# First projection weights from an array of their own, an early exponential, eleven warm-up matmuls and two value tiles ahead of the first scores, in an eight-core attention and mixture-of-experts layer

## The chip, the cores and the metric

The kernel runs as one program on the 8 cores of one Trainium2 chip, four cores on each of two dies. The metric is the device time of one execution in microseconds (us), that of the slowest core. A core has five engines that work side by side and wait for each other by semaphores: TensorE (PE in the profile; PEld is its weight load), VectorE (DVE), ScalarE (ACT), GpSimd (POOL) and SyncE (SP). Here SP only starts DMA transfers, and its rows are those of the queue, SPq. ACT starts two transfers too (ACTq).

## The reference, cut to what matters

`x` has 4 batches of 1024 tokens and 128 features; all arithmetic is float32.

```python
q = einsum('bse,hde->bhsd', x, Wq) + bq      # 16 heads of 64
k = einsum('bse,hde->bhsd', x, Wk) + bk
v = einsum('bse,hde->bhsd', x, Wv) + bv
scores = where(causal, -inf, q @ k.T / 8)
z = (softmax(scores) / 8) @ v                # per head
x = layernorm(x + z.reshape(b, s, h * dh) @ proj)
x = layernorm(x + ffn(x))                    # 16 experts, 2 per token by a softmax gate, and shared ones
```

`z` is reshaped without moving the head axis back, so half of the heads of one batch give half of the rows of its output.

## The kernel before, in words

Each core takes one batch and 8 of its 16 heads, so 512 of the 1024 output rows: nothing is exchanged between cores. The heads go in 4 pairs (n = 0 to 3); a pair has 8 query tiles of 128 rows, and each tile and head is one turn, so there are 64 turns, numbered `turn = 2 * g + h`, with g the running tile. Turn by turn, PE makes the scores of one tile and head (L442 for the first four tiles, L504 from turn 8 on) and adds the mask (L508); DVE takes the negated row maximum (L812); ACT takes the exponential (L712); DVE takes the reciprocal of the row sum (L817); POOL scales the probabilities (L338). Four turns later PE transposes them (L522), and eight turns after the first of its group it multiplies them with the values (L540). The order on each engine is written out by hand, as a loop over turns in each engine's block; the scores of a turn wait for the exponential of two turns before.

Precision: each operand of a projection is split into a high and a low part (tile `split`), and three products of the parts make one float32 product. So, before anything else, the inputs must be split. At the start the program runs like this.

- SP starts the loads in order: the first head pair's q and k weights (`w_qk`, columns 0 to 127 of each, 128 KB, in pieces of 512 bytes; semaphore `w0_in`), the second half of x (`x_in1`), the value weights (`w_v`, `wv_in`), the value bias, the other q and k weights, the output projection, the token rows, the gate and down weights. ACT starts the first half of x (`x_in0`) and the biases.
- DVE clears a tile of zeros. PE multiplies it by itself `WARM_UP` times (L448) into bank `ps_z`, which nobody reads.
- ACT takes the high part of the first weights (L749, two copies, for q and k) and of the two halves of x (L754). DVE takes the low parts (L942, L949). POOL splits the value weights (L361 high, L363 low; semaphore `wv_split`), then the other q and k weights (L367, L370, L376).
- PE projects q and k of pair 0, a half of the tokens at a time (`project_first`, L458 and L463, 6 matmuls per half). ACT and DVE take the result out as a high and a low part (L703, L796; jobs j = 0 to 3, two per half; each one of DVE's counts `m_freed`).
- After the job j = 1, SP starts copies within the core that put q and k of the pair into the stacked form for 128 rows of contraction (`stack`, L296 and L298: 4 copies for the first half of the tokens, 8 for the second, 2 MB in all). From turn 8 on (the constant `DIRECT` is 4 tiles) the scores read these stacked copies, so that turn 8 waits for all 12. The first 8 turns read q and k as they come out of the projection.
- The values of the 8 token tiles (`values(t)`, three matmuls each, L442, into `ps_z` for even and `ps_m` for odd t) are made in turns 0, 1, 2, 3, 4, 5, 5 and 6, after the scores of the turn; DVE adds the bias (L808). The first one waits for `wv_split`.

The line of the turn loop on PE that makes them is

```python
for use in M_AT[turn]:
    shared(use)
```

After the last turn come the experts: PE's matmuls L442, L609 and L626, ACT's L742, DVE's L910 and L917.

Of the kernel before, what the change touches and what calls it, by code (L numbers as in the profile page):

```python
# [21 lines left out]
ACT = mybir.ActivationFunctionType  # L22
# [3 lines left out]
P = 128  # L26
# [27 lines left out]
LAST_TURN = TURNS + T_LAG  # L54
WGU_STEPS = [STEPS - QT + k for k in (-1, 0, 0, 1, 2, 3, 4, 5, 6)]
V_TURNS = [0, 1, 2, 3, 4, 5, 5, 6]
WARM_UP = 8
QK_TURNS = [[7, 9, 11, 15]] + [[3, 7, 13, 15]] * (NPAIR - 2)
OUT_TURN = [2 * QT * (n + 1) + 11 for n in range(NPAIR - 1)]
XT_TURN = [min(turn + 6, TURNS - 1) for turn in OUT_TURN]  # L60
# [58 lines left out]
def layer(nc, d, out):  # L119
    with ExitStack() as ctx:  # L120
        def sb(name, shape, dt=F32):
            return ctx.enter_context(nc.sbuf_tensor(name, shape, dt))
# [9 lines left out]
        xraw = raw[:, 0:S]  # L132
        wqk_raw = raw[:, S:S + 2 * HCOLS].rearrange("p (w c) -> p w c", w=2)
        wv_raw = raw[:, S + 2 * HCOLS:S + 3 * HCOLS]
        split = sb("split", [P, 2 * (S + 3 * HCOLS)], F32R)
        xs = split[:, 0:2 * S].rearrange("p (i t) -> p i t", i=2)
        wqk = split[:, 2 * S:2 * S + 4 * HCOLS].rearrange("p (w i c) -> p w i c", w=2, i=2)
# [134 lines left out]
        with nc.Block() as block:  # L272
            @block.sync
            def _(sp):

                sp.dma_start(wqk_raw[:, :, 0:P], d["w_qk"][:, :, 0:P]).then_inc(w0_in, 16)
                sp.dma_start(xraw[:, BANK:S], d["xT"][:, BANK:S]).then_inc(x_in1, 16)
                sp.dma_start(wv_raw[:, :], d["w_v"]).then_inc(wv_in, 16)
                sp.dma_start(bv[:, :], d["b_v"]).then_inc(bv_in, 16)
                sp.dma_start(wqk_raw[:, :, P:HCOLS], d["w_qk"][:, :, P:HCOLS]).then_inc(wqk_in, 16)  # L280
                sp.dma_start(pw[:, :, :], d["proj"]).then_inc(pw_in, 16)
                sp.dma_start(x_tok[:, :, :], d["x_tok"].rearrange("(n p) e -> p n e", p=P)).then_inc(late_in, 16)
                sp.dma_start(gw[:, :], d["gate_w"]).then_inc(late_in, 16)
                sp.dma_start(wd[:, 0:ROUTED, :], d["w_down"]).then_inc(late_in, 16)
                sp.dma_start(wd[:, ROUTED, :], d["ws_down"]).then_inc(late_in, 16)

                def stack(n, chunk):

                    sp.wait_ge(m_freed, M_OF["qk", n, 2 * chunk + 1] + 1)
                    cols = slice(chunk * BANK, (chunk + 1) * BANK)  # L290
                    for h in range(2):
                        own = slice(h * DH, (h + 1) * DH)
                        for half in range(2):
                            to = slice(half * DH, (half + 1) * DH)
                            if n > 0 or chunk > 0:
                                sp.dma_start(q2[n % 2][to, h, :, cols].bitcast(F32), qk[own, :, 0, cols].bitcast(F32)  # L296
                                             ).then_inc(stacked[chunk], 16)
                            sp.dma_start(k2[n % 2][to, h, cols].bitcast(F32), qk[own, half, 1, cols].bitcast(F32)  # L298
                                         ).then_inc(stacked[chunk], 16)

                stack(0, 0)
                stack(0, 1)

                sp.wait_ge(wv_split, 1)
                sp.wait_ge(wqk_split, 1)
                sp.wait_ge(lo_split, 4)
                for i in range(2):
                    sp.dma_start(wgu_raw[:, i, 0:ROUTED, :], d["w_gate_up"][i]).then_inc(wgu_in, 16)
                    sp.dma_start(wgu_raw[:, i, ROUTED, :], d["ws_gate_up"][i]).then_inc(wgu_in, 16)
                stack(1, 0)  # L310
                stack(1, 1)
                for n in range(NPAIR):

                    sp.wait_ge(z_done, (n + 1) * MT)
                    if n > 0:
                        sp.wait_ge(m_filled, M_OF["out", n - 1] + 1)
                    for head in range(2):
                        for odd in range(2):
                            sp.dma_start(zs[odd * DH:(odd + 1) * DH, :, head, :],  # L320
                                         zt[head * DH:(head + 1) * DH, odd * BANK:(odd + 1) * BANK]
                                         .rearrange("p (q r) -> p q r", r=DH)).then_inc(z_moved, 16)
                    if n + 2 < NPAIR:
                        stack(n + 2, 0)
                        stack(n + 2, 1)
                for t in range(NPAIR):
                    sp.wait_ge(ob_done, t + 1)
                    sp.dma_start(out[t * P:(t + 1) * P, :], ob[:, t, :]).then_inc(stored, 16)
                sp.wait_ge(stored, NPAIR * 16)
# [108 lines left out]
            def _(pe):  # L438
# [138 lines left out]
                def shared(use):  # L577

                    if use[0] != "v":
                        pe.wait_ge(m_freed, M_OF[use])  # L580
                    elif use[1] >= 2:
                        pe.wait_ge(m_freed, M_OF[use] - 1)
                    {"qk": project, "v": values, "out": project_out, "xT": transpose_rows, "logits": logits,
                     "wT": transpose_weights}[use[0]](*use[1:])
# [46 lines left out]
                warm_up()  # L631
                for chunk in range(2):
                    project_first(chunk)
                for turn in range(LAST_TURN):
                    if turn < TURNS:
                        scores(*divmod(turn, 2))
                    if turn >= T_LAG:
                        transposes(*divmod(turn - T_LAG, 2))
                    for gm, part in V_AT.get(turn, ()):
                        weighted_values(gm, part)  # L640
                    for use in M_AT[turn]:
                        shared(use)
                    if turn in FFN_TURNS:
                        gate_up(FFN_TURNS.index(turn))
                for part in range(V_PARTS):
# [47 lines left out]
            def _(act):  # L693
# [50 lines left out]
                act.dma_start(xraw[:, 0:BANK], d["xT"][:, 0:BANK]).then_inc(x_in0, 16)  # L744
                act.dma_start(bqk[:, :, :], d["b_qk"]).then_inc(bias_in, 16)

                act.wait_ge(w0_in, 16)
                for which, scale in ((0, SCALE), (1, 1.0)):
                    nc.scalar.activation(wqk[:, which, 0, 0:P], wqk_raw[:, which, 0:P], ACT.Copy,  # L749
                                         scale=scale).then_inc(hi_split, 1)  # L750
                for chunk, x_in in enumerate((x_in0, x_in1)):
                    cols = slice(chunk * BANK, (chunk + 1) * BANK)
# [37 lines left out]
            def _(dve):  # L790
# [148 lines left out]
                dve.wait_ge(w0_in, 16)  # L939
                for which, scale in ((0, SCALE), (1, 1.0)):  # L940
                    dve.wait_ge(hi_split, which + 1)
                    nc.vector.scalar_tensor_tensor(out=wqk[:, which, 1, 0:P], in0=wqk_raw[:, which, 0:P], scalar=scale,  # L942
                                                   in1=wqk[:, which, 0, 0:P].bitcast(F32), op0=ALU.mult,
                                                   op1=ALU.subtract).then_inc(lo_split, 1)
                for chunk, x_in in enumerate((x_in0, x_in1)):
# [114 lines left out]
```

## Time and profile before

| | us |
|---|---|
| three runs | 202.08, 201.55, 200.14 |
| median of the runs | 201.55 |
| profiled execution: span of its slowest core (core 4) | 200.2 |
| spans of its eight cores | 197.2 to 200.2 |
| PE busy on core 4 | 184.0 (92% of the span) |
| DVE, ACT, POOL busy | 118.9, 106.0, 81.0 |

The span runs from a core's first instruction to its last; the profiled execution's time beyond its span is not shown apart. [...] A row of a timeline gives the start in us from the span's start, how long it lasted, the engine, the line and operation, the tiles as output<-inputs, how many instructions were merged, and in brackets the idle time of the engine just before and what ended it.

### The profile page before, as it was taken

How to read it: one execution, taken by the hardware profiler on the slowest of the kernel's cores; microseconds unless marked ns; L12 is line 12 of the kernel's file. 1: busy time of each engine (PE TensorE's matmuls, PEld its weight loads, DVE VectorE, ACT ScalarE, POOL GpSimd, SP SyncE). 2: the span in 40 equal slices, each digit the busy share in tenths (PEclk: the TensorE clock that was granted, in tenths of full speed). 3: DMA queues.
4: the chain of work that ended last, by engine and by line, in shares of the span. 5: the costliest groups of instructions: out<-in, count | busy, mean ns of one | idle time of the engine just before them, and what ended most of it. 6: DMA issues, size and time to landing. Idle time of an engine off the chain costs nothing.

```text
span 200.2 us, 4499 instructions; the slowest of 8 cores (197.2 to 200.2 us)
## 1 busy us (share of the span) xinstructions
PE 184.0 (92%) x1228; PEld 132.8 (66%) x1228; DVE 118.9 (59%) x316; ACT 106.0 (53%) x242; POOL 81.0 (40%) x120
## 2 busy tenths in 40 slices
PE   6399999999999999999999999989989999977790
PEld 2175667676756867675786766658657778978580
DVE  0438877855547568563756957476871436426663
ACT  0543467777646766775667666455786322063200
POOL 4483424345353442513255286986782000100032
PEclk9999999999999999999999999999999999996997
DMA  4879970861926940291693039160000032000010
GB/s 118 231 245 202 224 225 10 177 141 35 224 60 106 216 101 3 50 226 43 116 221 89 0 65 227 25 108 3 2 0 0 3 58 51 2 0 0 0 29 26
DMA packets 18583, 18.32 MB, mean 92 GB/s; under 512 B 9984, under 2 KB 11904, under 8 KB 18560
## 3 DMA queue, kind: packets, MB, share of 16 engines
q1 hardware_dynamic: 18272, 17.77, 39.0%
q10 hardware_dynamic: 288, 0.27, 0.4%
q8 instruction: 11, 0.18, 0.4%
q14 instruction: 12, 0.10, 0.2%
HBM read 4.14 MB, written 0.26 MB: 22 GB/s over the span
## 4 chain that ended last, share of the span: by engine, by line
PE 85%; issue 4%; DVE 3%; ACT 3%; DMA 2%; POOL 0%; SPq 0%; POOLq 0%; DVEq 0%; ACTq 0%
PE ps_s L504 19%; PE ps_z L540 19%; PE ps_t L522 16%; PE ps_s L442 9%; PE ps_m L442 6%; PE ps_t L626 4%; PE ps_m L552 4%; PE ps_s L508 2%; DMA raw<-xT 2%; PE ps_z L442 1%; PE ps_s L458 1%; PE ps_s L609 1%; PE ps_t L458 1%; PE ps_z L609 1%; ACT bv L742 1%
## 5 line engine op out<-in xcount | busy, mean ns | idle before, releaser
L338 POOL TENSOR_SCALAR probs<-probs,rinv 128x128 f32<-128x128 f32 (+7 forms) x64 | 47.7, 746 | 66.5 <-DVE rinv L817 66.5
L812 DVE TENSOR_REDUCE negmax<-ps_s 128x1 f32<-128x128 f32 (+7 forms) x64 | 48.4, 755 | 33.2 <-PE ps_s L508 32.8
L712 ACT ACTIVATE probs<-ps_s,negmax 128x128 f32<-128x128 f32 (+7 forms) x64 | 47.6, 743 | 24.2 <-DVE negmax L812 23.4
L504 PE MATMUL ps_s<-k,q 128*128 128x512 f32 (+3 forms) x176 | 45.4, 369 | 0.9 <-ACT probs L712 0.7
L522 PE MATMUL ps_t<-ident,probs 128*128 128x128 f32 x288 | 42.8, 275 | 0.8 <-ACT pt L688 0.6
L540 PE MATMUL ps_z<-pt,v 128*64 128x256 f32 (+1 forms) x320 | 40.2, 371 | 0.6 <-DVE pt L690 0.4
L504 PEld LDWEIGHTS ps_s<-k,q 128*128 128x128 f32 x176 | 28.5, 189 | 14.2 <-issue 11.4
L688 ACT COPY pt<-ps_t 128x512 f32<-128x512 f32 (+3 forms) x48 | 25.5, 531 | 22.8 <-PE ps_t L522 22.6
L522 PEld LDWEIGHTS ps_t<-ident,probs 128*128 128x128 f32 x288 | 30.8, 141 | 2.0 <-issue 1.5
L690 DVE COPY pt<-ps_t 128x128 f32<-128x128 f32 (+3 forms) x48 | 23.3, 485 | 8.4 <-PE ps_t L522 8.3
L540 PEld LDWEIGHTS ps_z<-pt,v 128*64 128x64 f32 x320 | 19.9, 136 | 12.4 <-issue 6.8
L442 PE MATMUL ps_s<-xn,split 128*128 128x256 f32 x108 | 17.3, 310 | 2.3 <-DVE probs L910 2.3
L409 POOL TENSOR_TENSOR veps<-mv,epst 128x1 f32<-128x1 f32 x8 | 1.5, 190 | 42.0 <-DVE mv L829 21.1
L442 PEld LDWEIGHTS ps_s<-xn,split 128*128 128x128 f32 x108 | 15.0, 208 | 3.5 <-issue 2.8
L442 PE MATMUL ps_m<-split 128*128 128x512 f32 x48 | 15.2, 424 | 0.0
L508 PE MATMUL ps_s<-maskb,identb 128*128 128x128 bf16 x64 | 14.7, 230 | 0.0
L508 PEld LDWEIGHTS ps_s<-maskb,identb 128*128 128x128 bf16 x64 | 6.1, 95 | 10.5 <-issue 9.1
L712 ACT ACTIVATION_READ_ACCUMULATOR probs<-ps_s,negmax 128x1 f32 x64 | 12.5, 195 | 0.0
L817 DVE RECIPROCAL rinv<-rowsum 128x1 f32<-128x1 f32 x64 | 9.8, 153 | 0.0
L742 ACT ACTIVATE bv<-ps_s 128x256 f32<-128x256 f32 x12 | 4.6, 384 | 8.8 <-PE ps_s L442 8.3
L442 PEld LDWEIGHTS ps_m<-split 128*128 128x128 f32 x48 | 7.9, 190 | 1.8 <-issue 1.2
L910 DVE TENSOR_TENSOR raw<-bv,ps_s 128x256 f32<-128x256 f32 x6 | 2.5, 421 | 9.6 <-ACT bv L742 9.6
(116 smaller groups left out, 187.9 us busy)
## 6 DMA issues: line engine op xcount, KB each, us to landing
q<-qk SPq DMA_DIRECT2D x28, 256.0 KB, 3.8
k<-qk SPq DMA_DIRECT2D x32, 128.0 KB, 3.6
zs<-zt SPq DMA_DIRECT2D x16, 128.0 KB, 3.0
raw<-w_gate_up SPq DMA_DIRECT2D x2, 512.0 KB, 5.6
pw<-proj SPq DMA_DIRECT2D x1, 512.0 KB, 8.4
wd<-w_down SPq DMA_DIRECT2D x1, 512.0 KB, 7.9
raw<-w_qk SPq DMA_DIRECT2D x1, 384.0 KB, 7.4
raw<-xT ACTq DMA_DIRECT2D x1, 256.0 KB, 2.8
```

The lines of the kernel that those rows point to most:

```text
L338: nc.gpsimd.tensor_scalar(row, row, rinv[:, h, g % RING:g % RING + 1], SCALE, ALU.mult, ALU.mult).then_inc(probs_done, 1)
L442: last = nc.tensor.matmul(bank, a[x], b[y], start=i == 0, stop=i == 2 and not open_end)
L504: nc.tensor.matmul(score_cols(g, h)[:, c0:c1], q2[n % 2][:, h, i, tile], k2[n % 2][:, h, c0:c1], start=i == 0, stop=i == 1 and c1 < w)
L508: nc.tensor.matmul(score_cols(g, h)[:, w - P:w], identb[:, :], maskb[:, :], start=False, stop=True).then_inc(scores_done, 1)
L522: last = nc.tensor.transpose(ps_t[:, u % 2, (kt - k0) * P:(kt - k0 + 1) * P], probs[:, h, g % RING, kt * P:(kt + 1) * P], ident[:, :])
L540: last = nc.tensor.matmul(ps_z[h * DH:(h + 1) * DH, i0 * P:2 * P], v[:, kt, cols], pt[:, h, gm % 2, kt, i0:2, :].rearrange("p i q -> p (i ...
L552: last = nc.tensor.matmul(ps_m[:, 0:E], zs[:, q].rearrange("p h r -> p (h r)"), pw[:, q, :], start=q == 0, stop=q == HP - 1)
L688: nc.scalar.copy(dst, src).then_inc(evac_act, 1)
L690: nc.vector.tensor_copy(dst, src).then_inc(evac_dve, 1)
L712: nc.scalar.activation(probs[:, h, g % RING, 0:w], score_cols(g, h), ACT.Exp, bias=negmax[:, h, g % RING:g % RING + 1], accum_out=rowsum[: ...
L812: nc.vector.tensor_reduce(negmax[:, h, g % RING:g % RING + 1], score_cols(g, h), AX.X, ALU.max, negate=True).then_inc(max_done, 1)
L817: nc.vector.reciprocal(rinv[:, h, g % RING:g % RING + 1], rowsum[:, h, g % RING:g % RING + 1]).then_inc(rinv_done, 1)
```

## The change: what it does

Four edits, all at the start of the program.

1. The first pair's q and k weights come from an input array of their own (`w_first`, [128, 2, 128], laid out so that a partition's kilobyte is in one piece) into a tile of their own (`w0_raw`; the order below drops the number and prints `w_raw`). It is still the first transfer on SP's queue, and of the same 128 KB. ACT's and DVE's splits read that tile.
2. ACT runs an exponential on two columns of the zeros, after DVE has cleared them, ahead of its wait for the weights.
3. `WARM_UP` goes from 8 to 11.
4. The values of token tiles 0 and 1 are made between `project_first` and turn 0, and no longer in turns 0 and 1.

```diff
-WARM_UP = 8
+WARM_UP = 11
+EARLY_VALUES = 2
+EARLY = [("v", t) for t in range(EARLY_VALUES)]
...
+        w0_raw = sb("w0_raw", [P, 2, P])
+        warm = sb("warm", [P, 2])
...
-                sp.dma_start(wqk_raw[:, :, 0:P], d["w_qk"][:, :, 0:P]).then_inc(w0_in, 16)
+                sp.dma_start(w0_raw[:, :, :], d["w_first"]).then_inc(w0_in, 16)
...
                 warm_up()
                 for chunk in range(2):
                     project_first(chunk)
+                for t in range(EARLY_VALUES):
+                    values(t)
                 for turn in range(LAST_TURN):
...
                     for use in M_AT[turn]:
-                        shared(use)
+                        if use not in EARLY:
+                            shared(use)
...
+                act.wait_ge(zeroed, 1)
+                nc.scalar.activation(warm[:, :], zeros[:, 0:2], ACT.Exp)
+
                 act.wait_ge(w0_in, 16)
                 for which, scale in ((0, SCALE), (1, 1.0)):
-                    nc.scalar.activation(wqk[:, which, 0, 0:P], wqk_raw[:, which, 0:P], ACT.Copy,
+                    nc.scalar.activation(wqk[:, which, 0, 0:P], w0_raw[:, which, :], ACT.Copy,
                                          scale=scale).then_inc(hi_split, 1)
...
-                    nc.vector.scalar_tensor_tensor(out=wqk[:, which, 1, 0:P], in0=wqk_raw[:, which, 0:P], scalar=scale,
+                    nc.vector.scalar_tensor_tensor(out=wqk[:, which, 1, 0:P], in0=w0_raw[:, which, :], scalar=scale,
...
+            "w_first": qk_w[:, half, 0:P].transpose(2, 0, 1),
```

PE, from the warm-up to the scores of turn 2, before (`ps_s<-qk` are scores, `ps_s<-maskb,identb` their mask, `ps_z<-split` and `ps_m<-split` values; `ps_s<-split` and `ps_t<-split` are the first projection):

```order
L448 MATMUL ps_z<-zeros 128x512 x8
L458 MATMUL ps_s<-split 128x512 x4
L463 MATMUL ps_s<-split 128x512 x2
L458 MATMUL ps_t<-split 128x512 x4
L463 MATMUL ps_t<-split 128x512 x2
L442 MATMUL ps_s<-qk 128x128 x3
L508 MATMUL ps_s<-maskb,identb 128x128
L442 MATMUL ps_z<-split 128x512 x3
L442 MATMUL ps_s<-qk 128x128 x3
L508 MATMUL ps_s<-maskb,identb 128x128
L442 MATMUL ps_m<-split 128x512 x3
L442 MATMUL ps_s<-qk 128x256 x3
```

The same stretch of PE with the change, where the lines have moved by four:

```order
L452 MATMUL ps_z<-zeros 128x512 x11
L462 MATMUL ps_s<-split 128x512 x4
L467 MATMUL ps_s<-split 128x512 x2
L462 MATMUL ps_t<-split 128x512 x4
L467 MATMUL ps_t<-split 128x512 x2
L446 MATMUL ps_z<-split 128x512 x3
L446 MATMUL ps_m<-split 128x512 x3
L446 MATMUL ps_s<-qk 128x128 x3
L512 MATMUL ps_s<-maskb,identb 128x128
L446 MATMUL ps_s<-qk 128x128 x3
L512 MATMUL ps_s<-maskb,identb 128x128
L446 MATMUL ps_s<-qk 128x256 x3
```

Both value tiles now stand ahead of both first scores, so that `wv_split` is waited for before turn 0; from turn 2 on nothing has moved.

ACT at its start, with the change (before, the row with `warm` is not there and the third row reads `raw`):

```order
L751 DMA raw<-xT 128x512
L752 DMA bqk<-b_qk 128x8
L755 ACTIVATE warm<-zeros 128x2
L759 ACTIVATE split<-w_raw 128x128 x2
L764 ACTIVATE split<-raw 128x512 x2
```

The exponential is now the first activation of the program. DVE's, POOL's and SP's orders are the same as before, but for the tile that DVE's first split reads and the array that SP's first transfer reads.

## Rows read from the trace of the kernel before

**Rows 1.** Spans of cores 4 and 7, with the mean granted TensorE clock.

```profile
core 4: 200.2 us, clock 0.986
core 7: 197.4 us, clock 0.987
```

**Rows 2.** The page's chain of work that ended last, by engine.

```profile
PE 85%; issue 4%; DVE 3%; ACT 3%; DMA 2%; POOL 0%; SPq 0%; POOLq 0%; DVEq 0%; ACTq 0%
```

**Rows 3.** Timeline of core 4, from the warm-up to the first values.

```profile
1.88 3.57 PE L448 MATMUL ps_z<-zeros 128*128 128x512 bf16 x8 [1.88 <-DVE zeros L937]
...
6.08 1.28 ACT L749 ACT_TABLE_LOAD   x1 [6.08 <-DMA raw<-w_qk]
...
7.38 0.51 ACT L749 ACTIVATE split<-raw 128x128 fp32r<-128x128 f32 x2
...
8.88 2.04 PE L458 MATMUL ps_s<-split 128*128 128x512 f32 x4 [3.43 <-DVE split L942]
...
9.43 1.72 POOL L363 TENSOR_TENSOR split<-raw,split 128x512 fp32r<-128x512 f32 x1
...
12.98 0.74 DVE L796 SCALAR_TENSOR_TENSOR qk<-ps_s,bqk,qk 128x512 fp32r<-128x512 f32 x1
...
13.80 2.45 SPq L298 DMA_DIRECT2D k<-qk  x4
...
14.05 0.55 PE L442 MATMUL ps_s<-qk 64*128 64x128 f32 x3
...
14.53 0.23 PE L508 MATMUL ps_s<-maskb,identb 128*128 128x128 bf16 x1
...
14.57 0.94 PE L442 MATMUL ps_z<-split 128*128 128x512 f32 x3
```

**Rows 4.** Timeline of core 4, turn 0's maximum and exponential, turn 2's scores.

```profile
16.10 0.28 DVE L812 TENSOR_REDUCE negmax<-ps_s 128x1 f32<-128x128 f32 x1
...
16.48 0.37 ACT L712 ACTIVATE probs<-ps_s,negmax 128x128 f32<-128x128 f32 x1 [1.23 <-DVE negmax L812]
...
17.08 0.59 PE L442 MATMUL ps_s<-qk 64*128 64x256 f32 x3 [0.17 <-ACT probs L712]
```

**Rows 5.** Timeline of PE on core 0, first projection.

```profile
7.94 1.16 PE L458 MATMUL ps_s<-split 128*128 128x512 f32 x4 [2.50 <-ACT split L754]
...
9.41 1.86 PE L458 MATMUL ps_t<-split 128*128 128x512 f32 x4
```

**Rows 6.** Stretches on core 0: length, busy us (count), granted clock, DMA share, GB/s.

```profile
6.00:7.90 1.90, 0.00 (x0) 0.00 (x0) 0.60 (x3) 1.68 (x4) 0.00 (x0) 1.00 0.61 180
...
9.00:12.00 3.00, 3.00 (x9) 1.93 (x7) 1.79 (x3) 1.47 (x3) 2.83 (x2) 0.57 0.99 302
```

**Rows 7.** Timeline of POOL on core 6, low part of the value weights.

```profile
10.98 1.28 POOL L363 TENSOR_TENSOR split<-raw,split 128x512 fp32r<-128x512 f32 x1
```

**Rows 8.** Timelines of PE, turn 8's first matmuls, core 4 and then core 7.

```profile
27.93 0.79 PE L504 MATMUL ps_s<-k,q 128*128 128x512 f32 x4
...
26.82 0.88 PE L504 MATMUL ps_s<-k,q 128*128 128x512 f32 x4 [0.73 <-DMA k<-qk]
```

**Rows 9.** The chain on core 7, first and last stacking copy: start, length.

```profile
12.06 0.53 SPq L298
...
20.36 6.33 DMA k<-qk
```

**Rows 10.** Stretches: core 7, then core 4; last columns DMA share and GB/s.

```profile
12.00:27.00 15.00, 14.13 (x67) 8.84 (x67) 11.50 (x27) 6.95 (x21) 8.38 (x11) 1.00 1.03 248
...
14.00:15.00 1.00, 1.00 (x7) 0.84 (x7) 0.23 (x1) 1.00 (x2) 0.57 (x1) 1.00 0.19 68
```

**Rows 11.** DMA issues of core 4: size, us to landing; last row issued at 22.1.

```profile
raw<-xT ACTq DMA_DIRECT2D x1, 256.0 KB, 2.8
...
raw<-w_qk SPq DMA_DIRECT2D x1, 128.0 KB, 4.9
...
k<-qk SPq DMA_DIRECT2D x1, 128.0 KB, 3.9
```

## The prediction

> **What bounds the kernel now.** I read four views in this order: the cores' spans, the chain of waits, the timelines of the first 28 us on several cores, and the stretches with their DMA share. The spans show that the time is not one core's story: in one execution core 4 needs 200.2 us and core 7 197.4 [rows 1]. The chain of the slowest core is TensorE for 85% [rows 2]; so after the start nearly every microsecond is PE work that the change doesn't touch, and what can move is when that work begins. The timeline shows that on core 4 PE stands idle for 3.43 us after the warm-up, waiting for the low part of the first weights; ACT only gets to the high part after a table load of 1.28 us that starts when the weights have landed [rows 3]. Then the first projection runs at the lower clock level: 12 matmuls fill 8.88 to 14.05, 5.2 us, where core 0 had its first four through in 1.16 us instead of 2.04 [rows 3, 5]. Turn 0's scores start at 14.05, turn 2's at 17.08, turn 8's at 27.93, with PE without a gap in the last stretch [rows 3, 4, 8]. From turn 8 on core 4 needs 200.2 - 27.93 = 172.3 us, and I take that as fixed. So the question is when turn 8 can start.
>
> Turn 8 has a second condition, the twelve stacking copies. On core 4 they aren't the last to come: the last is issued at 22.1 and lands 3.9 us later, at 26.0 [rows 11], before PE needs it. On core 7, whose projection was earlier, they are: issued from 12.06 on, the last one at 20.36, landed 6.33 us later at 26.7, and PE waited 0.73 us for it [rows 8, 9]. That early core therefore shows what an earlier start is worth to the copies.
>
> **The change part by part.**
>
> *The exponential.* It brings the table load forward to about 2 us, where ACT has nothing to do. ACT's first copy then starts at 7.38 - 1.28 = 6.1, and PE's projection at 8.88 - 1.28 = 7.6 [rows 3].
>
> *The own array.* The trace has no row for these 128 KB in pieces of a kilobyte. Bounds: no gain, the 4.9 us of the present transfer; or the 2.8 us of twice the bytes in longer pieces, issued at the same time on ACT's queue [rows 11], so up to 2.1 us. A loss is not excluded by more than the nearness of the first row; I put it at 0.2 us at most. I take 0, by the row of the same size and queue. It costs the sum little, as another wait comes later (below).
>
> *Eleven warm-ups.* 3.57 us for 8 is 0.45 each, so 11 end at 1.88 + 4.9 = 6.8 at the latest [rows 3]. On core 4 that is before 7.6, so the three cost nothing. Their worth: PE idles 0.8 us instead of 3.43 before the projection, so I expect the higher level (2.4 GHz) there. The row of core 0 gives its price: the second half's matmuls start 9.41 - 7.94 = 1.47 us after the first half's [rows 5], so 12 take about 3 us. The projection then ends near 10.6 and not at 14.05.
>
> *Queries, keys and copies.* On core 4 the low part of job 1 ends at 12.98 + 0.74 = 13.7, which is 4.8 us after the projection starts [rows 3]. With the first half's six matmuls 1.1 us shorter (2.6 less 1.5) it would be 3.7 us after 7.6, at 11.3. The copies start there, 2.5 us earlier than at 13.80.
>
> *Two value tiles first.* Here the change adds a wait: PE now stands at `wv_split` ahead of turn 0, and behind it on PE are all scores. On core 4 POOL is done with it at 9.43 + 1.72 = 11.15, on core 6, the latest, at 10.98 + 1.28 = 12.3 [rows 3, 7]. Nothing in the change makes the value weights land sooner. Two value tiles take 2 x 0.87 us (14.57 to the next scores at 15.44), so 1.75, and 0.15 for the wake-up: turn 0's scores start at 13.05 on core 4 and at 14.2 on core 6. From there to turn 2: 0.7 us of scores and mask (14.05 to 14.76), 0.1 to DVE's start, 0.38 from the maximum to the exponential, 0.60 from there to the scores of turn 2 [rows 3, 4]: 1.8 us. The 1.3 us that the maximum waited before, for DVE's last two low parts, are gone, because these finish ahead of the scores. Turn 2: 14.85 on core 4 and 16.0 on core 6, against 17.08 on core 4 before.
>
> *Turn 2 to turn 8.* The same work as before, 27.93 - 17.08 = 10.85 us. PE would be ready for turn 8 at 25.7 on core 4, and at 26.85 on core 6.
>
> *The copies again.* Two prices. By core 4 they need 26.0 - 13.8 = 12.2 us from their start: 11.3 + 12.2 = 23.5, no wait. By core 7 they need 14.6 us: 25.9; and if the DMA engines are simply full, 26.7 whatever the start. Core 7's engines were full, share 1.03 over 15 us; core 4's had a hole while it waited for its projection, 0.19 at 14 to 15 us [rows 10]. An earlier start closes that hole and meets loads that are still running, so core 7 is the nearer row, and I take 26.3, between its two readings. [...]
>
> *Sum.* Turn 8 starts at the later of PE (25.7 to 26.85, by core) and the copies (26.3): 26.3 on most cores, about 26.7 on the latest. Before it was 27.93 on the slowest. Gain 1.2 to 1.6 us, I take 1.3: a span of 200.2 - 1.3 = 198.9. The profiled span lies 1.35 below the median of the three runs (201.55); I carry the difference over as it is: 201.55 - 1.3 = **200.25**.
>
> **The rivals.**
>
> *A, the forecast (chance 0.56):* value weights and copies together hold turn 8 at 26.3 to 26.9. Time 199.9 to 200.6, and with the runs' spread 199.3 to 201.2.
>
> *B, the copies keep core 4's pace and the value weights come sooner (0.22).* The shorter first transfer frees the engines, `wv_split` comes half a microsecond earlier on the late cores, and turn 8 starts at 25.5 or before. For it: the first transfer has half as many pieces. Against it: the full DMA engines of core 7. Gain 27.93 - 25.5 = 2.4, time 199.1.
>
> *C, no change (0.14).* The copies land at 27.5 on some core, since they now run into loads that are not done; the landing of 6.33 us on core 7 against 3.9 on core 4 is for it, the 26.7 of the same core is against it. Gain 0.4 or less: 201.2 to 201.6. The edits not doing what they say belongs here: if the table load came back ahead of the copies, the start would still be bound by the value weights.
>
> *D, slower (0.08): the wait for the value weights costs the clock.* PE would be done with the projection at about 10.3 on an early core and would then stand until 12.3, 2 us. Core 0 shows that such a gap can be dear: PE idle for 2.50 us before 7.94, and the granted clock was 0.57 in 9 to 12 us, so at 1.2 GHz for most of it, and the second half's four matmuls took 1.86 us instead of 1.16 [rows 5, 6]. At that level the two value tiles take 2.6 us, the scores of turns 0 and 1 0.5 more each, and the following turns lose up to 1 us: turn 2 on core 6 at 12.3 + 0.15 + 2.6 + 2.3 = 17.35, turn 8 at 28.7 to 29.2. That is 0.8 to 1.3 us later than 27.93, so 202.3 to 202.9. It decides from the point at which value weights are split later than about 11.9 at the lower level, or than 13.4 at the higher. Against it: the warm-up and the projection have been going for 8 us by then, and the stall is shorter than core 0's. The Trainium skill (TensorE: Matmul & The Clock Gate, HAM oscillation — how this bites in real kernels) warns of just this form, bursts of matmuls with waits for data between them, each wait putting the clock back to half rate; core 0's row agrees that it happens.
>
> **How the numbers follow.** The prediction is A's: 200.25, printed as 200.2. The range takes in B on one side, with half a microsecond for the spread of runs: 198.6; on the other C and D's lower end: 202.1. A difference of 1% (2.0 us) is about what a measurement of this kernel can tell from none. Faster by over 1% means under 199.5: B nearly whole (0.19) and the low edge of A (0.08), 0.27. Slower by over 1% means over 203.6: D on a core with late value weights, 0.05. The rest, 0.68, lies within. A's own range is 199.3 to 201.2.
>
> **What would show it.** The table load of ACT near 2 us and none at the weights' landing; 11 warm-ups ending by 6.8; the first projection's four matmuls near 1.2 us each time; PE idle between the projection and the values, ended by POOL's L363 row of the changed kernel, for 0.5 us on early value weights and 2 us on late ones; turn 0's scores at 13 to 14.2; turn 2 at 14.8 to 16; turn 8 with a wait for DMA k<-qk on several cores, near 26.3 to 26.8. The prediction is wrong if turn 8 starts under 25.5 on all cores (B), if the copies land after 27.3 (C), if the values take over 0.4 us per matmul (D), or if the 172.3 us after turn 8 change.

## The result: slower, by the clock of a few cores

| | before | after |
|---|---|---|
| median of 21 runs each | 201.76 us (200.14 to 203.39) | 209.2 us (203.28 to 231.64) |
| ratio, 95% interval | | 1.011 [1.0059, 1.016] |
| profiled execution: span of the slowest core | 200.2 | 206.8 (time of the run 208.39) |
| start of turn 2, of turn 8 on the slowest core | 17.08, 27.93 [rows 4, 8] | 18.09, 34.44 |
| from turn 8 to the end on that core | 172.3 | 172.4 |

The forecast was 200.2 in a range of 198.6 to 202.1: the time is above it, where a gain was forecast. The ratio leaves out the runs in which one die took over 1% longer than the other at a lower clock, or which took over 1.5% longer than the fastest, 18 of the 21 here, so that it understates what the median shows. In the three shortest times of the changed kernel (203.28, 203.4, 204.57) the slowest core is one with a mean clock of 0.961 or 0.962, too. Over all 21, 89 of 168 core spans of the changed kernel had a mean clock under 0.965; in the 19 runs of the kernel before that stand beside the first experiments it was 2 of 152.

The spans and mean granted clocks of the changed kernel, core by core:

```profile
core 0: 202.1 us, clock 0.971
core 1: 203.9 us, clock 0.963
core 2: 197.4 us, clock 0.986
core 3: 205.9 us, clock 0.942
core 4: 198.7 us, clock 0.988
core 5: 195.3 us, clock 0.996
core 6: 198.4 us, clock 0.986
core 7: 206.8 us, clock 0.946
```

Before, the eight lay between 197.2 and 200.2 [rows 1]. Now they lie 11.5 us apart, and the order of the spans is nearly that of the clocks. Core 5 is what the change was to be for all: 195.3. The page, which describes core 7, has one line that shows where its clock was, a fortieth of the span (5.2 us) per digit, and the chain, to be read against [rows 2]:

```profile
PEclk9985559999999999999999999999999999996998
...
PE 85%; DMA 4%; issue 3%; DVE 2%; POOL 2%; ACT 1%; SPq 0%; POOLq 0%; DVEq 0%; ACTq 0%
```

Half clock (1.2 GHz) from the fourth to the sixth slice, partly in the third, and full speed after it, but for slices at the end of the span that the kernel before has as well (core 4 there: 181.0 to 184.4 us). The chain says PE as before, and the busy share of PE is 92% in both kernels: neither of the two shows the loss.

The good core first. Timeline of core 5 of the changed kernel, to be read against [rows 3, 4]:

```profile
1.88 4.51 PE L452 MATMUL ps_z<-zeros 128*128 128x512 bf16 x11 [1.88 <-DVE zeros L947]
...
2.05 1.28 ACT L755 ACT_TABLE_LOAD   x1 [2.05 <-DVE zeros L947]
...
4.81 0.51 ACT L759 ACTIVATE split<-w_raw 128x128 fp32r<-128x128 f32 x2 [1.26 <-DMA w_raw<-w_first]
...
6.10 1.21 PE L462 MATMUL ps_s<-split 128*128 128x512 f32 x4
...
10.23 0.94 PE L446 MATMUL ps_z<-split 128*128 128x512 f32 x3 [1.10 <-POOL split L367]
...
13.60 0.59 PE L446 MATMUL ps_s<-qk 64*128 64x256 f32 x3 [0.46 <-ACT probs L719]
...
15.62 0.94 PE L446 MATMUL ps_m<-split 128*128 128x512 f32 x3
...
24.45 0.79 PE L508 MATMUL ps_s<-k,q 128*128 128x512 f32 x4
```

The table load lies in idle time, the projection starts at 6.10 at full speed, one wait for the value weights of 1.10 us, one of 0.46 us ahead of turn 2, and turn 8 at 24.45 without a wait. The same places on core 7:

```profile
9.90 1.16 PE L462 MATMUL ps_t<-split 128*128 128x512 f32 x4 [1.65 <-ACT split L764]
...
13.36 1.30 PE L446 MATMUL ps_z<-split 128*128 128x512 f32 x3 [1.83 <-POOL split L367]
...
18.09 0.98 PE L446 MATMUL ps_s<-qk 64*128 64x256 f32 x3
...
21.60 1.63 PE L446 MATMUL ps_m<-split 128*128 128x512 f32 x3
...
34.44 0.74 PE L508 MATMUL ps_s<-k,q 128*128 128x512 f32 x3
```

Two waits, 1.65 us for the second half of x and 1.83 us for the value weights, and then no wait at all: but three value matmuls take 1.63 us where core 5 needs 0.94. The 9.99 us between the two cores at turn 8 divide as follows: the value weights are split 13.36 - 10.23 = 3.1 us later; from there to turn 2 it is 4.73 us against 3.37, 1.4 us; from turn 2 to turn 8 16.35 us against 10.85, 5.5 us. So 6.9 of the 10 us are the clock. The stretches of core 7, and then of core 5, tell the same (length, busy us and count of PE, PEld, DVE, ACT and POOL, granted clock, DMA share, GB/s):

```profile
15.00:20.00 5.00, 4.95 (x17) 3.43 (x16) 2.33 (x7) 1.00 (x5) 2.02 (x2) 0.50 1.00 221
20.00:25.00 5.00, 5.00 (x15) 2.98 (x14) 2.07 (x5) 1.05 (x4) 2.64 (x3) 0.50 0.86 201
...
20.00:25.00 5.00, 5.00 (x24) 3.19 (x23) 3.98 (x10) 2.11 (x6) 1.17 (x2) 1.00 0.97 256
```

PE is busy 5.00 us of 5.00 on both, with 15 matmuls on one and 24 on the other. A full busy share says nothing of the rate; the granted clock and the count do.

The clock fell, by the records, on core 7 from 13.7 to 30.8 us, on core 3 from 18.4 to 35.5 (after a shorter fall during its projection), on core 1 from 18.2 to 28.4. On core 0 it fell later, behind a wait of another kind:

```profile
27.28 1.51 PE L508 MATMUL ps_s<-k,q 128*128 128x512 f32 x4 [2.36 <-DMA k<-qk]
```

That is turn 8, whose last stacking copy came 2.36 us late; its first four matmuls then take 1.51 us instead of 0.79. On core 4 the same happened after a wait of 1.34 us. Cores 2, 5 and 6 kept the higher level until 178 us and later.

The three cores on which the clock fell ahead of turn 8 are also those on which the loads landed last: the second half of x 6.7 to 7.4 us after its issue and the value weights 7.2 to 7.7, against 4.3 to 5.7 and 4.7 to 5.6 on the other five. Core 7 waited 3.5 us in two waits for them, core 5 1.1 in one. Late loads are not needed for a fall, though: in e7 below, core 0 fell with 5.0 and 5.3.

### The profile page after: what moved, and what is told of

Read it like the earlier page. It is cut to its first block, busy times and chain, and to the rows that moved or that the text cites. A ratio compares the mean times of both kernels' runs of the same rounds, so it can differ in the third digit from the quotient of the medians.

```text
span 206.8 us, 4507 instructions; the slowest of 8 cores (195.3 to 206.8 us)
## 1 busy us (share of the span) xinstructions
PE 190.7 (92%) x1231; PEld 136.7 (66%) x1231; DVE 118.8 (57%) x316; ACT 106.6 (52%) x243; POOL 81.1 (39%) x120
## 4 chain that ended last, share of the span: by engine, by line
PE 85%; DMA 4%; issue 3%; DVE 2%; POOL 2%; ACT 1%; SPq 0%; POOLq 0%; DVEq 0%; ACTq 0%
PE ps_s L508 19%; PE ps_z L544 18%; PE ps_t L526 15%; PE ps_s L446 11%; PE ps_m L446 7%; PE ps_t L630 4%; DMA raw<-w_v 4%; PE ps_m L556 4%; PE ps_s L512 3%; PE ps_z L446 3%; POOL split L365 1%; PE ps_s L613 1%; PE ps_z L613 1%; POOL split L367 1%; ACT bv L749 1%
## 5 line engine op out<-in xcount | busy, mean ns | idle before, releaser
L544 PEld LDWEIGHTS ps_z<-pt,v 128*64 128x64 f32 x320 | 19.9, 136 | 12.3 <-issue 6.8
L446 PE MATMUL ps_m<-split 128*128 128x512 f32 x48 | 17.1, 468 | 0.0
L719 ACT ACTIVATION_READ_ACCUMULATOR probs<-ps_s,negmax 128x1 f32 x64 | 12.6, 197 | 0.0
L446 PEld LDWEIGHTS ps_m<-split 128*128 128x128 f32 x48 | 9.1, 216 | 2.2 <-issue 1.2
L446 PE MATMUL ps_s<-qk 64*128 64x128 f32 (+3 forms) x24 | 8.6, 482 | 0.0
```

Source lines behind the costliest of these rows:

```text
L446: last = nc.tensor.matmul(bank, a[x], b[y], start=i == 0, stop=i == 2 and not open_end)
L544: last = nc.tensor.matmul(ps_z[h * DH:(h + 1) * DH, i0 * P:2 * P], v[:, kt, cols], pt[:, h, gm % 2, kt, i0:2, :].rearrange("p i q -> p (i ...
L719: nc.scalar.activation(probs[:, h, g % RING, 0:w], score_cols(g, h), ACT.Exp, bias=negmax[:, h, g % RING:g % RING + 1], accum_out=rowsum[: ...
```

## The experiments

Three theories stood after this. **The sparse stretch:** the warm-up brings PE to 2.4 GHz early, then come waits and light work (value weights, turns 0 and 1 without values between their scores, 0.46 us for the first exponential), the clock falls there, and the busy first turns don't bring it back for many microseconds (the expectations call it the clock theory). **The copies:** they run into loads that aren't done, and the wait at turn 8 costs the time (the copies theory). **The warm-up itself:** three more matmuls, or the higher level so early, lead to a lower clock later (the power theory). Each table row has the median of all runs, that of the kernel before on the same chip, the ratio formed as above where there is one, and how many core spans had a mean clock under 0.965.

| run | median | before | ratio | low clock |
|---|---|---|---|---|
| e1_no_early_values | 203.73 | 201.78 | 1.0103 [1.0021, 1.0184] | 5 of 32 |
| e2_warm8 | 207.31 | 201.78 | | 21 of 48 |
| e3_values_alone | 203.78 | 201.78 | 1.0031 [0.9975, 1.0087] | 6 of 80 |
| e4_array_exp | 204.47 | 201.78 | 1.0094 [1.005, 1.0137] | 7 of 88 |
| e5_fillers | 203.85 | 201.74 | 1.0047 [0.9997, 1.0098] | 8 of 80 |
| e6_fillers_late_loads | 201.76 | 201.74 | 0.9976 [0.9934, 1.0018] | 0 of 80 |
| e7_late_loads | 208.31 | 201.74 | | 12 of 32 |
| e8_no_warm_up | 207.43 | 201.74 | | 1 of 32 |
| e9_before_late_loads | 201.87 | 202.34 | 0.9981 [0.9949, 1.0014] | 0 of 96 |
| e10_scores_first | 201.09 | 202.34 | 0.9931 [0.9887, 0.9975] | 0 of 96 |
| e11_x_on_act | 202.23 | 202.34 | 0.9981 [0.9938, 1.0023] | 4 of 96 |
| e12_fill_values_wait | 207.17 | 202.34 | | 14 of 32 |

### The parts one by one

**e1: all but the early values.**

```diff
-EARLY_VALUES = 2
+EARLY_VALUES = 0
```

> The change without its fourth part: the two value tiles are back in turns 0 and 1, the rest stays. Clock theory (TensorE reaches the first turns at the higher clock level and then meets a sparse stretch: the wait for the value weights, turns 0 and 1 with scores alone, the wait for the stacking copies; the granted clock falls there and stays at the lower level for 3 to 17 us of attention): the wait for the value weights is still there behind turn 0's scores, but turns 0 and 1 have their values again, so fewer cores fall; median 199 to 204 us. Power theory (all cores at the higher level earlier make the chip throttle whatever stands in the first turns): as with the whole change, near 209 us. Copies theory (the loss comes from turn 8's wait for the copies and what follows it): the copies start as early as with the whole change, so 205 to 209 us.

203.73 us. By the medians about 5.5 of 7.4 us come back, and low clocks go from 89 of 168 core spans to 5 of 32, so most of the loss hangs on the early values, but not all; the ratios, 1.0103 and 1.011, don't show this difference. In the profile core 1 is at half clock from 12.6 to 26.2 us after a wait of 0.91 us for the projection's result, core 2 from 13.4 to 16.8, and cores 0, 4 and 7 fall behind waits of 2.36 to 3.65 us for the copies at turn 8.

**e2: all, with 8 warm-up matmuls.**

```diff
-WARM_UP = 11
+WARM_UP = 8
```

> The change with 8 warm-up matmuls again. Clock theory: TensorE projects at the lower level on most cores, is raised by the projection, and meets the same sparse stretch with values ahead of the scores; cores still fall, 203 to 209 us. Power theory: the cores come to the higher level later and one after another, as before the change: 200 to 201 us. Copies theory: the copies start some 2 us later, 202 to 205 us.

207.31 us: the three matmuls are not the cause. The other half of the third theory, the higher level so early, isn't tried here, as six of the eight cores reach it at 4.5 to 5.9 us also with 8 matmuls; e5 and e6, which reach it at 4.9 to 7.9 us and keep it through the first turns (but for one core of e6), speak against it. Five cores fell between 12 and 17 us, core 2 from 12.1 until 36.0.

**e3: the kernel before with the early values alone.**

```diff
+EARLY_VALUES = 2
+EARLY = [("v", t) for t in range(EARLY_VALUES)]
...
+                for t in range(EARLY_VALUES):
+                    values(t)
...
-                        shared(use)
+                        if use not in EARLY:
+                            shared(use)
```

> The kernel before with the fourth part alone: two value tiles ahead of turn 0. Clock theory: no wait for the value weights is left, since the projection ends at about 14 us, but turns 0 and 1 have scores alone; some cores fall, 202 to 207 us. Power theory: nothing is earlier, so as before, 201 to 202 us. Copies theory: as before, 201 to 202 us.

203.78 us as a median, though the ratio doesn't tell it from no change. In the profile one core falls in the first turns, core 2 at 15.6 to 19.0 us, after a wait of 1.14 us for the value weights, which no other core has, and the 0.46 us ahead of turn 2 that every core now has. Three more (0, 1 and 7) drop to the lower level for 3.4 us at the start of the projection, as cores 0 and 7 did before. On the seven cores other than core 2 the level rose at 12.3 to 13.6 us, just ahead of the two turns of scores alone and the 0.46 us, and stayed: these alone don't bring a fall. By the medians this part alone makes 2.0 us of the 7.4.

**e4: the own array and the exponential alone.**

```diff
-WARM_UP = 11
-EARLY_VALUES = 2
+WARM_UP = 8
+EARLY_VALUES = 0
```

> The change without the early values and with 8 warm-up matmuls: only the own array and the early exponential. The first weights are split about 2.5 us earlier. Clock theory: the projection still runs at the lower level and raises the clock as in the kernel before, the turns are as before; nearly no core falls and the start is 1 to 2 us earlier: 199.5 to 201 us. Power theory: 200 to 201 us. Copies theory: the copies start earlier and are limited by the DMA engines: 200.5 to 202 us.

204.47 us, a miss. An earlier projection is no gain by itself: the work that follows it waits now for ACT's x, DVE's result and POOL's value weights (0.3 to 0.9 us each on the cores that fell), and on core 1, whose span of 202.9 us sets the time, the clock is down from 13.3 to 26.9 us. Cores 2, 3 and 6 fell too, at 11.6 to 12.2 us and for 6.8 us, and end at 197.7 to 198.0; the four without a fall lie at 196.6 to 199.1. So the clock theory was too narrow: these falls came with values in turns 0 and 1, behind short waits around the projection's end. The four cores that fell had their level raised at 4.8 to 6.5 us, three of the other four only at 10.1 to 13.3.

### Filling the stretch, and the loads

**e5: the whole change, and matmuls on zeros that nobody reads:** two between the projection's halves, five ahead of the first values, two after turn 1's scores.

```diff
+FILL = [2, 5, 2]
...
+                def fill(bank, count):
+                    for i in range(count):
+                        nc.tensor.matmul(bank, zeros[:, 0:P], zeros[:, :], start=True, stop=True)
...
+                    fill(ps_z[:, :], FILL[chunk])
...
+                    if turn == 1:
+                        fill(ps_s[:, 1, BANK:S], FILL[2])
```

> The whole change, with matmuls on zeros where TensorE waited in its trace: 2 between the halves of the projection, 5 ahead of the values, 2 after turn 1's scores. They compute nothing that is used. Clock theory: the granted clock falls on far fewer cores between 12 and 20 us, the falls after turn 8's wait for the copies stay; median 200 to 204 us. Rival (it is the early start itself, or what the turns themselves do at the higher level, not the waits): the falls stay and the fillers cost up to 2 us more, 209 to 212 us. Copies theory: as the whole change, 208 to 210 us.

203.85 us: by the medians 5.4 us back, and in the profile no core falls between 8 and 25 us (the eight low clocks of the table are all in two runs of over 215 us, 218.77 and 228.59). Core 3, as it went through the place where it fell before:

```profile
11.81 0.93 PE L447 MATMUL ps_z<-split 128*128 128x512 f32 x3 [0.42 <-POOL split L368]
...
14.54 0.59 PE L457 MATMUL ps_s<-zeros 128*128 128x512 bf16 x2
15.16 0.59 PE L447 MATMUL ps_s<-qk 64*128 64x256 f32 x3
...
17.19 0.94 PE L447 MATMUL ps_m<-split 128*128 128x512 f32 x3
```

And its stretch from 16 to 20 us:

```profile
16.00:20.00 4.00, 4.00 (x19) 2.39 (x19) 3.07 (x9) 1.62 (x6) 2.67 (x4) 1.00 1.05 217
```

Turn 2 starts without a wait, as the two fillers end where the exponential comes, the values take 0.94 us for three, and the granted clock is 1.00 where it fell in the changed kernel (18.4). This is what the first theory says. What is left is the wait at turn 8: core 7 waited 1.79 us for the copies, fell at 30.9 and needed 202.8 us; the other seven 196.6 to 198.5.

**e6: e5, with the five loads that nothing needs early (output projection, token rows, gate and down weights) started after the copies.** The diff shows the first of the five, which the other four follow.

```diff
-                sp.dma_start(pw[:, :, :], d["proj"]).then_inc(pw_in, 16)
...
+                sp.dma_start(pw[:, :, :], d["proj"]).then_inc(pw_in, 16)
```

> The same fillers, and the loads that are needed late (projection, token rows, gate and down weights, 1.4 MB) issued behind the stacking copies instead of ahead of them. Clock theory: turn 8's wait and the falls behind it go too; 196.5 to 200 us. Rival on the early start: 207 to 211 us. Copies theory: 203 to 206 us.

201.76 us, no wait at turn 8, no core span of 80 with a low clock. That is above the 196.5 to 200 us that the clock theory expected. A wait ahead of the projection stays, 2.18 us on core 7, for the first weights and the first half of x (landed 5.1 and 6.2 us after their issue), with a fall at 8.7 to 12.1 and a span of 200.2. Cores 2, 4 and 0 waited 1.56, 1.03 and 0.42 us there without a fall; the seven others lie at 195.7 to 198.9.

**e7: the whole change with the late loads of e6, no fillers.**

```diff
-                sp.dma_start(pw[:, :, :], d["proj"]).then_inc(pw_in, 16)
...
+                sp.dma_start(pw[:, :, :], d["proj"]).then_inc(pw_in, 16)
```

> The whole change with only the loads moved behind the copies, no fillers. Clock theory: falls between 12 and 20 us stay, those behind turn 8's wait go; 204 to 208 us. Rival on the early start: the same. Copies theory: turn 8 no longer waits, and with that the loss goes: 197 to 200 us.

208.31 us. No core waits at turn 8, and the loss stays: the second theory falls as the main cause. Core 5, its wait and a stretch behind it:

```profile
13.18 1.47 PE L446 MATMUL ps_z<-split 128*128 128x512 f32 x3 [1.86 <-POOL split L367]
```

```profile
20.00:28.00 8.00, 8.00 (x23) 5.23 (x23) 4.04 (x11) 2.17 (x7) 3.27 (x4) 0.51 0.90 228
```

It reaches turn 8 at 35.62 us, where the six cores that kept the clock do at 24.27 to 26.29. Two of these, cores 1 and 2, waited as long for the value weights, 1.82 and 1.85 us.

**e8: no warm-up and no early values.**

```diff
-WARM_UP = 11
-EARLY_VALUES = 2
+WARM_UP = 0
+EARLY_VALUES = 0
```

> Own array and early exponential, no warm-up at all, values back in their turns. Clock theory: the projection starts about 2.5 us earlier than before the change but at the lower level, without a gap up to the turns, and raises the clock at its end; no falls in the first turns, 199 to 201 us. Rival on the early start (the copies and the turns come early here too): falls as in the run with the own array and the exponential alone, 203 to 205 us. Copies theory: 200.5 to 202 us.

207.43 us, a miss. Seven cores get their higher level at 10.3 to 13.8 us, out of the projection, as in the kernel before. Core 5 doesn't; it waited 0.75 us between the projection's halves, but core 3 waited 1.10 us there and did rise, so the wait alone doesn't explain it. Core 5's timeline, and stretches of core 5 and then of core 0:

```profile
9.49 2.05 PE L462 MATMUL ps_t<-split 128*128 128x512 f32 x4 [0.75 <-ACT split L764]
```

```profile
14.00:26.00 12.00, 12.00 (x33) 7.35 (x33) 5.75 (x15) 2.98 (x11) 5.61 (x6) 1.00 0.97 218
...
14.00:26.00 12.00, 11.85 (x58) 7.52 (x58) 9.23 (x23) 5.29 (x17) 5.42 (x9) 1.00 1.02 241
```

**e9: the kernel before with the late loads.**

```diff
-                sp.dma_start(pw[:, :, :], d["proj"]).then_inc(pw_in, 16)
...
+                sp.dma_start(pw[:, :, :], d["proj"]).then_inc(pw_in, 16)
```

> The kernel before with only the late loads issued behind the stacking copies. Clock theory: the first turns are as before and no core falls there; turn 8's wait of 0.3 to 0.7 us on the early cores goes, which are not the slowest: 200.5 to 201.8 us. Copies theory: turn 8 was near the bound by the copies on every core, so 199.5 to 200.8 us.

201.87 us, no change that can be told: before, the copies were hardly waited for (0.73 us on core 7 [rows 8], 0.28 on core 0, nowhere else).

**e12: the whole change with the five fillers ahead of the values only.**

```diff
+FILL = [0, 5, 0]
...
+                    fill(ps_z[:, :], FILL[chunk])
```

> The whole change with only the 5 fillers ahead of the values. Clock theory, if the wait for the value weights is the gap that matters: 202 to 205 us, as with all nine fillers. If turns 0 and 1 without values matter as much: 205 to 208 us. Rival on the early start: 209 us or more.

207.17 us: as bad as the change. Seven cores fell, six of them between 15.7 and 18.4 us, so behind turns 0 and 1 and not in the wait for the value weights. Core 5 didn't even have that wait; its only wait after the projection was the 0.46 us, and the clock fell at 16.2 us:

```profile
14.23 0.59 PE L447 MATMUL ps_s<-qk 64*128 64x256 f32 x3 [0.46 <-ACT probs L727]
...
16.28 1.63 PE L447 MATMUL ps_m<-split 128*128 128x512 f32 x3
```

Core 7, timeline and a stretch behind it:

```profile
12.81 0.93 PE L447 MATMUL ps_z<-split 128*128 128x512 f32 x3 [0.95 <-POOL split L368]
...
15.00 0.55 PE L447 MATMUL ps_s<-qk 64*128 64x128 f32 x3
...
16.18 0.59 PE L447 MATMUL ps_s<-qk 64*128 64x256 f32 x3 [0.46 <-ACT probs L727]
```

```profile
20.00:28.00 8.00, 8.00 (x22) 4.97 (x21) 3.98 (x9) 1.62 (x5) 1.40 (x3) 0.50 0.99 245
```

What e5 had and this kernel hasn't are the fillers after turn 1's scores and those between the projection's halves. The first stand next to the falls, the others 7 us or more ahead of them; the two were not tried apart.

### A better order

**e10: scores first, the stretch filled.** Own array, exponential, 11 warm-ups, late loads, no early values; fillers: two between the halves, three ahead of turn 0's scores, two between them and the first values.

```diff
-EARLY_VALUES = 2
+FILL = [2, 3, 2]
+EARLY_VALUES = 0
...
+                    if turn == 0:
+                        fill(ps_s[:, 0, BANK:S], FILL[2])
```

> Own array, early exponential, 11 warm-ups, late loads behind the copies, the values back in turns 0 and 1, and fillers on zeros where the run without the early values waited: 2 between the halves, 3 ahead of turn 0's scores, 2 between these and the first values. Clock theory: no falls in the first turns, and the first scores need not wait for the value weights: 199 to 201 us, below the kernel before. Rival on the early start: 203 to 205 us.

201.09 us against 202.34, ratio 0.9931 [0.9887, 0.9975]: 0.7% faster than the kernel before and the best of all here, though less than the 1% that the prediction took for the least that can be told, and just above the 199 to 201 us expected. Which of its parts brings the gain isn't shown, as none of them was left out by itself. Core 4, 195.0 us:

```profile
9.38 0.82 PE L457 MATMUL ps_z<-zeros 128*128 128x512 bf16 x3
10.13 0.55 PE L447 MATMUL ps_s<-qk 64*128 64x128 f32 x3
...
10.92 1.04 PE L447 MATMUL ps_z<-split 128*128 128x512 f32 x3
...
13.29 0.62 PE L447 MATMUL ps_s<-qk 64*128 64x256 f32 x3
```

Turn 8 starts at 24.17 to 27.70 on the eight cores. The slowest, core 6 with 199.3 us, waited 2.17 us and fell at 8.3 to 11.7:

```profile
8.04 1.84 PE L467 MATMUL ps_s<-split 128*128 128x512 f32 x4 [2.17 <-ACT split L772]
```

`ps_s` is the first half of the projection, so what came late is the first half of x (6.0 us after its issue), not the second, for which PE waited on no core of this run.

**e11: e10 with that half of x started from ACT's queue.**

```diff
-                sp.dma_start(xraw[:, BANK:S], d["xT"][:, BANK:S]).then_inc(x_in1, 16)
...
+                act.dma_start(xraw[:, BANK:S], d["xT"][:, BANK:S]).then_inc(x_in1, 16)
```

> The same with the second half of x issued from ACT's queue ahead of the biases. The slowest cores of the run with fillers and late loads were those on which that half landed late. If the queue decides that landing, another 0.5 to 1 us: 198.5 to 200.5 us; if the shared engines do, no difference to the run before it in this list.

202.23 us, ratio 0.9981: nothing gained, and there was little to gain, since e10 didn't wait for that half. Cores 3 and 5 waited 2.42 and 1.81 us ahead of the projection, core 3 for the first half of x and core 5 for the first weights. Nor did the half itself come sooner: it landed 5.3 to 7.4 us after its issue, in e10 4.3 to 6.9. This agrees with the Trainium skill (DMA: Bandwidth & Descriptors, Issuing engines are not separate DMA queues): transfers run on the same 16 DMA engines whichever engine starts them.

## Why the prediction was wrong

- **The exponential:** right. The table load starts at 2.05 us, none at the landing.
- **The own array, taken as 0:** close on average, not core by core. On core 4 it landed in 3.2 us against 4.9 [rows 11], on seven cores in 3.1 to 3.9 (5.2 on core 3); but over the eleven profiled executions with the own array the mean of all cores is 4.0 us (3.0 to 6.2), over the three without 4.3 (3.5 to 5.1). ACT's first copy is at 4.81 us on core 5, not at 6.1, and the projection at 6.10, not 7.6.
- **Eleven warm-ups and the projection:** right where x was there. They end at 6.39 us on core 5 (6.8 forecast), and its 12 matmuls lie between 6.10 and 9.13, the 3 us of the sum. Not priced: the second half of x, which then came late on some cores (1.65 us on core 7).
- **The value weights:** the wait was forecast at 11.15 to 12.3 us. Core 5 had them at 10.23, core 7 only at 13.36, beyond the forecast's latest. "Nothing in the change makes the value weights land sooner" was wrong for four cores, where they landed 1.0 to 1.1 us sooner after their issue than before (core 5: 4.8 us against 5.8), as in rival B; that they would land 1.1 to 1.6 us later on cores 1, 3 and 7 (core 7: 7.6 against 6.5) was not in the sum.
- **"The same work as before, 10.85 us" from turn 2 to turn 8:** this is the step that failed. It held to the hundredth on core 5 (24.45 - 13.60), and it was 16.35 us on core 7, 17.57 on core 3 and 15.30 on core 1, none of which waited in it. Same work is same time only at the same clock.
- **The copies, 26.3:** met on cores 4 and 6, where they were waited for and turn 8 began at 26.51 and 26.39, and too early on a core that was early. On core 0 they were issued from 10.06 on, the last at 19.06, which took 8.09 us and landed at 27.15, 17.1 us from their start; the nearest row had 14.6. (The sum's other bound, "about 26.7 on the latest", should have been its own 26.85.) The shape of rival C was nearly right for core 0; that the wait costs the clock as well wasn't in C.
- **From turn 8 on, 172.3 us:** held, 170.9 to 172.4 on seven cores; 174.8 on core 0, which fell there.
- **Rival D:** its mechanism was the right one, with a chance of 0.08 and a price of 0.8 to 1.3 us at turn 8. Its sign, values at over 0.4 us per matmul, is in core 7's rows (1.30 and 1.48 us for three). Its price was mis-sized, since it let the clock come back with the first turns, as on core 0 before [rows 6], where the projection followed. Measured: 34.44 - 27.93 = 6.5 us at turn 8, nearly all of the 6.6 between the spans. The range, said to take in D's lower end, stopped at 202.1, under D's own 202.3. And the reason against it, "the warm-up and the projection have been going for 8 us by then", did not count: in the changed kernel the clock fell on three cores after just that.

What the forecast overlooked is what the kernel before did with its late start. There, on six of eight cores, PE did the projection at half clock nearly without a gap; the level rose at its end or behind it (11.1 to 13.9 us), and then values stood between all the early scores and covered the wait for the first exponential but for 0.2 us. The change takes the values from that place and puts a wait ahead of them. In the profiled pair four cores are 1.2 to 2.4 us faster by it and four are 3.7 to 9.4 us slower, and the time is that of the slowest. For a kernel whose bursts of matmuls wait for data, the Trainium skill (TensorE: Matmul & The Clock Gate, HAM oscillation — how this bites in real kernels) advises to restructure the loop so that TensorE keeps the higher level; e5, e6 and e10, which fill the waits with matmuls on zeros, agree that taking the waits away keeps it. The same page of the Trainium skill (What's actually happening) puts the cost of the way up at under 1% of a typical kernel's span; core 5 of e8, with 208.3 us against 195.8 on core 0 (6%), speaks against that, and so the measurement decides.

Open: which part of the stretch lets the clock fall (the waits ahead of it, the two turns of scores alone, the 0.46 us, or some of them together), why it does so on some cores and not on others with the same waits, and why the turns after it, with PE busy throughout, bring it back on one core after 3 us and on another after 24. Runs of 215 us and more, with mean clocks of 0.78 to 0.89 on two to four cores, came with the changed kernel (6 of 21; the median of the others is 208.77), with e5, e7 and e12 and, on the last chip, with the kernel before too; none of them was profiled, and nothing here explains them.

## What to carry to other kernels

Before moving work out of a stretch, ask whether it was what kept TensorE going there: a start that comes sooner and then waits can be worth less than a later one without gaps, and a few matmuls on zeros in the gaps cost less than the clock. Read the granted clock and the count of matmuls by stretch and core, since the busy share stays at 100% at half rate. With eight cores and a time set by the slowest, a term that is right for the typical core is not yet a forecast.

## What the runs showed of the hardware

- Once at 1.2 GHz, PE stayed there on some cores through work that filled it: 17.1 us on core 7 of the changed kernel, 23.9 us on core 2 of e2 (12.1 to 36.0), from the start to 37.9 us on core 5 of e8. On others it was back after 3.4 us (core 4 of the changed kernel). The same turns kept the 2.4 GHz on cores that came to them with it.
- Short waits came ahead of falls: on core 3 of the changed kernel 0.65 us and, later, 0.46 us, on core 5 of e12 the 0.46 us alone of those behind the projection. With waits of 1.34 and 1.10 us and the same 0.46, cores 0 and 5 kept the clock at that place, so a forecast can give a chance here, not a fact.
- 128 KB in pieces of a kilobyte landed in 3.1 to 5.2 us over the eight cores; the same bytes from the wider array had taken 3.8 to 4.9, so seven cores gained, and one lost. In the other profiled runs with the own array it was 3.0 to 6.2.
- The granted clock's column can't show a lower level that was there from the start (e8).
